# The token bias's transfer moves from the ScalarE queue to the SyncE queue, and the constants are issued right behind the first patches

## The chip, the cores and the metric

The kernel runs on one core of one Trainium2 chip, in one launch. The metric is the device time of that launch in microseconds. TensorE (PE) multiplies matrices, VectorE (DVE) and ScalarE (ACT) work elementwise and reduce, GpSimd (POOL) does the rest, and SyncE (SP) does nothing but issue transfers. ACT can issue transfers too: SP and ACT have a queue each, shown as q1 and q10 in the profile, and both feed the core's 16 DMA engines.

## The reference

The input is 64 clips of 375 times 2 samples. They are cut into overlapping patches, 4 a clip, 256 values a patch, so there are 256 tokens. Five blocks follow, with a layer norm ahead of each of the last four:

```
proj = patches @ tok_W + tok_b;  h = layernorm(proj, eps=1e-3) * gamma + beta
h = h + proxy attention(layernorm(h))      # 16 proxies, causal sum within a clip
h = h + expert retrieval(layernorm(h))     # 8 heads, top 16 of 64 keys, twice, top 16 of pairs
h = h + clip attention(layernorm(h))       # two MLPs of 512, softmax within a clip
h = h + mixture of experts(layernorm(h))   # 8 experts of 256, best two
```

The change touches only the inputs of the first line: `tok_b`, the patches, and the packed constants, which hold an identity matrix, `gamma`, `beta`, the causal mask and the proxies.

## The kernel before

The 256 tokens are two tiles of 128, t = 0 and t = 1. Each engine has one program with a fixed order written by hand, and semaphores tie the programs together. An engine that waits on a semaphore does nothing that stands behind the wait, and this holds for its DMA issues as well. PSUM has two banks `chain[t]` and six banks `wide`.

**Loads.** SP issues `tok_w` (128 partitions of 1 KB, L261), `patches[1]` (128 of 1 KB, L262), `keyw` in two halves (128 of 4 KB each, L264), `later`, `rows`, `mlpw`, and the two expert weights (L265 to L269). ACT issues `patches[0]` (L910), waits until `bias_rows` is zeroed (L911), issues the token bias, one row of 512 B, into the first row of `bias_rows` (L912), then `const` (128 of 2,116 B, L913), and then loads its activation table (L914). The wait is there because VectorE writes zeros over all of `bias_rows` (L1215), its second instruction, behind the memset of `busy` (L1214).

**Token projection.** TensorE first runs 11 matmuls on the tile `busy` (`stay_warm`, L462, called at L771). Then `token_bias(0)` (L470) puts ones @ bias_rows into `chain[0]`, and waits for the bias to land (L469). `project(0)` (L478) adds the two halves of patches @ tok_w. The same two steps follow for tile 1, where `project(1)` waits for `patches[1]` (L476). `proxy_mean` (L485) waits for `const`. Then come 3 filling matmuls, `turn_h0(0)` (L492), which transposes and scales the tile in one matmul and waits for `scaled` and `rstd_diag`, 5 filling matmuls, and `proxy_products(0)` (L516). The keys are folded at L501, among what follows, and need `keyw`.

**VectorE** goes token_stats(0) (L1242), variance(0) (L1230), token_centre(0) (L1249, waits for `const`), token_stats(1), variance(1), token_out(0) (L1257), token_centre(1), and so on. **ScalarE** goes log_var(0) (L923), inverse_std(0) (L929), spread_rstd(0) (L937, waits for `const`), log_var(1), inverse_std(1), keep_h0_t(0) (L943). So token_stats(1) on VectorE, which needs no constants, stands behind token_centre(0), which does.

**Later stages.** VectorE searches the top keys and pairs of both tiles (L1321 to L1353), and TensorE then does the MLPs and the experts (L654 to L755). Only `mlpw` and the expert weights are first used there.

Of the kernel before, what the change touches and what calls it, by code (L numbers as in the profile page):

```python
# [49 lines left out]
def build(nc, patches_in, tok_w_in, tok_b_in, const_in, later_in, rows_in, keyw_in, mlpw_in, w1_in, w2_in, out):  # L50
    with ExitStack() as ctx:
        def sb(name, shape):
            return ctx.enter_context(nc.sbuf_tensor(name, shape, F32))
# [4 lines left out]
        def sem(name):  # L58
            return ctx.enter_context(nc.semaphore(name))
# [6 lines left out]
        def nth(t, n):  # L66
# [8 lines left out]
        bias_rows = sb("bias_rows", [128, D])  # L75
# [105 lines left out]
        tok_w_s, tok_b_s, const_s, later_s, rows_s, mlpw_s, w1_s, w2_s, stored = (  # L181
            sem(n) for n in ("tok_w_in", "tok_b_in", "const_in", "later_in", "rows_in", "mlpw_in",
                             "w1_in", "w2_in", "stored"))
        consts_set, zeros_set, busy_set, bias_rows_set = (
            sem(n) for n in ("consts_set", "zeros_set", "busy_set", "bias_rows_set"))
# [73 lines left out]
        @block.sync  # L259
        def _(sp):  # L260
            sp.dma_start(tok_w[:, :, :], tok_w_in).then_inc(tok_w_s, 16)  # L261
            sp.dma_start(patches[:, 1, :, :], patches_in[1, :, :, :]).then_inc(patches_s[1], 16)  # L262
            for b in range(2):
                sp.dma_start(keyw[:, b, :, :], keyw_in[b, :, :, :]).then_inc(keyw_s[b], 16)  # L264
            sp.dma_start(later[:, :], later_in).then_inc(later_s, 16)  # L265
            sp.dma_start(rows[:, :], rows_in).then_inc(rows_s, 16)
            sp.dma_start(mlpw[:, :], mlpw_in).then_inc(mlpw_s, 16)
            sp.dma_start(w1[:, :, :, :], w1_in).then_inc(w1_s, 16)
            sp.dma_start(w2[:, :, :, :], w2_in).then_inc(w2_s, 16)  # L269
            for t in range(TILES):  # L270
                sp.wait_ge(acc_ready[t], EXPERTS)
                sp.dma_start(out[t * 128:(t + 1) * 128, :], acc[:, t, EXPERTS, :]).then_inc(stored, 16)
            sp.wait_ge(stored, 16 * TILES)
# [634 lines left out]
        @block.scalar  # L908
        def _(act):
            act.dma_start(patches[:, 0, :, :], patches_in[0, :, :, :]).then_inc(patches_s[0], 16)  # L910
            act.wait_ge(bias_rows_set, 1)  # L911
            act.dma_start(bias_rows[0:1, :], tok_b_in).then_inc(tok_b_s, 16)  # L912
            act.dma_start(const[:, :], const_in).then_inc(const_s, 16)  # L913
            nc.scalar.preload_act_table_set("natural_log_exp_and_others")  # L914

# [943 lines left out]
```

## Time and profile before

| | us |
|---|---|
| Median of 2 runs | 73.11 |
| The two runs | 71.19 and 75.04 |
| Profiled execution, its own time | 71.01 |
| Span of the profiled execution | 69.2 |
| Outside the span (71.01 less 69.2) | 1.8 |

Times in the profile count from the start of the span. "Busy" is time with work in an engine, and the chain that ended last names, step by step, what released what. PE is busy for 61.0 us (with filling matmuls), DVE for 47.8, ACT for 36.4 and POOL for 20.2. The granted clock of TensorE is 1.00 throughout. A landing is the time at which a transfer's semaphore is complete, counted from the issue.

### The profile page before, as it was taken

What the parts mean: (1) busy time and instruction counts of PE and PEld (TensorE: products, weight loads), DVE (VectorE), ACT (ScalarE), POOL (GpSimd) and SP (SyncE); (2) the same over time, 40 slices, a digit from 0 to 9 for tenths busy, and PEclk for the clock granted to TensorE, in tenths of its full rate; (3) what the DMA queues carried; (4) which work ended last, traced back from release to release, by engine and by line L of the source; (5) the groups of instructions that cost most, each with busy time, mean ns of one, the idle gap of its engine ahead of it and who ended that gap; (6) DMA issues with size and microseconds to landing.
All of it is one profiled execution on the core that took longest, in us unless ns stands there. A gap on an engine that the chain in (4) does not pass through costs nothing.

```text
span 69.2 us, 1596 instructions
## 1 busy us (share of the span) xinstructions
PE 61.0 (88%) x456; PEld 52.3 (76%) x456; DVE 47.8 (69%) x336; ACT 36.4 (53%) x122; POOL 20.2 (29%) x68
## 2 busy tenths in 40 slices
PE   3995799987979689899989998999999999999960
PEld 2694658867848466688689786699998999999950
DVE  2002785899999999999999978445442567475560
ACT  0702485475588980501626572359882557487600
POOL 6200024220350097852757798020000000000000
PEclk9999999999999999999999999999999999999999
DMA  0799999994000000000000000000000000001001
GB/s 0 244 235 362 415 422 424 417 445 180 9 0 0 0 0 0 5 5 0 0 14 0 0 0 0 0 0 0 5 0 0 0 9 0 0 0 38 0 0 38
DMA packets 1882, 5.65 MB, mean 82 GB/s; under 512 B 209, under 2 KB 1106, under 8 KB 1490
## 3 DMA queue, kind: packets, MB, share of 16 engines
q1 hardware_dynamic: 1584, 5.16, 19.4%
q10 hardware_dynamic: 290, 0.40, 1.9%
q8 instruction: 3, 0.05, 0.3%
q14 instruction: 5, 0.04, 0.2%
HBM read 5.43 MB, written 0.13 MB: 80 GB/s over the span
## 4 chain that ended last, share of the span: by engine, by line
PE 46%; DVE 34%; DMA 8%; ACT 3%; issue 3%; POOL 2%; ACTq 1%; DVEq 0%; POOLq 0%
PE wide L736 11%; PE wide L755 9%; DVE rest L1326 8%; DMA const<-const_dram 8%; DVE best L1321 6%; DVE best L1332 5%; PE wide L654 4%; PE wide L665 4%; PE wide L684 3%; DVE left L1353 2%; DVE left L1342 2%; PE wide L501 2%; PE chain L654 2%; DVE acc L1511 2%; DVE pair_top L1348 1%
## 5 line engine op out<-in xcount | busy, mean ns | idle before, releaser
L462 PE MATMUL wide<-busy 128*128 128x256 bf16 x95 | 13.8, 290 | 1.2 <-DVE busy L1214 1.2
L462 PEld LDWEIGHTS wide<-busy 128*128 128x128 bf16 x95 | 9.8, 105 | 3.2 <-DVE busy L1214 1.2
L1109 ACT ACTIVATE hid<-wide,later 128x128 f32<-128x128 f32 x32 | 9.1, 364 | 3.4 <-PE wide L736 3.4
L736 PE MATMUL wide<-xt,w 128*128 128x128 f32 x64 | 8.7, 279 | 0.0
L755 PE MATMUL wide<-w,hid 128*128 128x128 f32 x56 | 8.0, 278 | 0.0
L736 PEld LDWEIGHTS wide<-xt,w 128*128 128x128 f32 x64 | 7.9, 192 | 0.0
L755 PEld LDWEIGHTS wide<-w,hid 128*128 128x128 f32 x56 | 7.1, 192 | 0.2
L1326 DVE MATCH_REPLACE8 rest<-best,scores 128x64 f32<-128x64 f32 x32 | 6.4, 203 | 0.0
L293 POOL TENSOR_TENSOR pairs<-best 128x32 f32<-128x32 f32 (+3 forms) x20 | 4.6, 263 | 6.1 <-DVE best L1332 6.1
L1332 DVE MAX8 best<-rest 128x8 f32<-128x64 f32 x32 | 5.7, 205 | 0.0
L1321 DVE MAX8 best<-scores 128x8 f32<-128x64 f32 x32 | 5.5, 205 | 0.0
L567 PE MATMUL wide<-keymat,z_t 128*128 128x256 f32 (+1 forms) x20 | 4.6, 351 | 0.8 <-ACT keymat L978 0.7
L1511 DVE SCALAR_TENSOR_TENSOR acc<-wide,gate_w,acc 128x128 f32<-128x128 f32 x12 | 4.2, 350 | 1.2 <-PE wide L755 0.6
L985 ACT ACTIVATE scores<-wide 128x256 f32<-128x256 f32 (+1 forms) x10 | 3.4, 341 | 2.5 <-PE wide L567 2.3
L567 PEld LDWEIGHTS wide<-keymat,z_t 128*128 128x128 f32 x20 | 2.9, 191 | 1.3 <-ACT keymat L978 0.9
L923 ACT ACTIVATE lnvar<-mv,eps 128x1 f32<-128x1 f32 x8 | 2.3, 290 | 2.9 <-DVE mv L1230 2.9
L1018 ACT ACTIVATE top_exp<-top_shift,kappa 128x32 f32<-128x32 f32 (+1 forms) x6 | 2.0, 326 | 2.7 <-POOL top_shift L321 2.7
L1242 DVE BATCH_NORM_STATS2 stats<-chain 128x6 f32<-128x128 f32 x2 | 0.6, 294 | 4.1 <-PE chain L478 4.1
L654 PE MATMUL wide<-xt,mlpw 128*128 128x128 f32 x24 | 3.3, 280 | 0.0
L406 POOL TENSOR_TENSOR h_centred<-h,mv 128x128 f32<-128x128 f32 x2 | 0.8, 399 | 7.9 <-DVE mv L1230 7.9
L592 PE MATMUL chain<-const,share 128*54 128x128 f32 x20 | 2.8, 277 | 0.4 <-POOL share L341 0.3
L1342 DVE MATCH_REPLACE8 left<-pair_top,pairs 128x54 f32<-128x54 f32 x16 | 3.0, 194 | 0.0
(195 smaller groups left out, 138.3 us busy)
## 6 DMA issues: line engine op xcount, KB each, us to landing
w<-w_dram SPq DMA_DIRECT2D x2, 1024.0 KB, 11.6
mlpw<-mlpw_dram SPq DMA_DIRECT2D x1, 1280.0 KB, 8.9
keyw<-keyw_dram SPq DMA_DIRECT2D x2, 512.0 KB, 6.0
const<-const_dram ACTq DMA_DIRECT2D x1, 264.5 KB, 5.6
later<-later_dram SPq DMA_DIRECT2D x1, 176.0 KB, 6.4
patches<-patches_dram ACTq DMA_DIRECT2D x1, 128.0 KB, 2.9
tok_w<-tok_w_dram SPq DMA_DIRECT2D x1, 128.0 KB, 2.7
patches<-patches_dram SPq DMA_DIRECT2D x1, 128.0 KB, 2.7
```

Of the source, the lines that this page charges most:

```text
L293: pool.tensor_tensor(pairs[:, t, hs, at:at + ni * nj].rearrange("p h (i j) -> p h i j", j=nj), best[:, t, hs, 0, i0:i0 + ni].unsqueeze(3). ...
L462: nc.tensor.matmul(bank[:, 0:256], busy[:, 0:128], busy[:, :], start=True, stop=True)
L567: nc.tensor.matmul(score_bank[t][q][:, 0:(h1 - h0) * 2 * KEYS], z_t[:, t, :], keymat[:, h0:h1, :, :].rearrange("f h a k -> f (h a k)"), st ...
L654: last = nc.tensor.matmul(mlp_bank[t][i][:, c * 128:(c + 1) * 128], (wk1_t, we1_t)[i // 2][:, u * 128:(u + 1) * 128], xt[:, t, 0, :], star ...
L736: last = nc.tensor.matmul(hid_bank[n % len(hid_bank)][:, f * 128:(f + 1) * 128], w1[:, e, f, :], xt[:, t, 1, :], start=True, stop=True)
L755: last = nc.tensor.matmul(to[:, 0:D], hid[:, t, e, f, :], w2[:, e, f, :], start=(f == 0), stop=(f == FCH - 1))
L1109: last = nc.scalar.activation(hid[:, t, e, f, :], hid_bank[n % len(hid_bank)][:, f * 128:(f + 1) * 128], ACT.Relu, bias=b1[:, unit:unit + 1])
L1321: nc.vector.max(best[:, t, hd, a, 0:8], scores[:, t, hd, a, :]).then_inc(best8, 1)
L1326: nc.vector.match_replace(rest[:, t, hd, a, :], best[:, t, hd, a, 0:8], scores[:, t, hd, a, :], REMOVED).then_inc(rest_ready, 1)
L1332: nc.vector.max(best[:, t, hd, a, 8:16], rest[:, t, hd, a, :]).then_inc(best16, 1)
L1342: nc.vector.match_replace(left8[:, t, hd, :], pair_top[:, t, hd, 0:8], pairs[:, t, hd, :], REMOVED).then_inc(left8_ready, 1)
L1511: nc.vector.scalar_tensor_tensor(acc[:, t, e + 1, :], expert_bank[t][e][:, 0:D], gate_w[:, t, e:e + 1], before, ALU.mult, ALU.add)\
```

## The change

The wait for the zeroed `bias_rows` and the token bias's transfer leave ACT's program and go to SP's, between `tok_w` and `patches[1]`. On ACT, `const` is now issued directly behind `patches[0]`. Nothing else is touched: the same bytes are moved, and all that waits on them waits on the same semaphores.

```diff
         @block.sync
         def _(sp):
             sp.dma_start(tok_w[:, :, :], tok_w_in).then_inc(tok_w_s, 16)
+            sp.wait_ge(bias_rows_set, 1)
+            sp.dma_start(bias_rows[0:1, :], tok_b_in).then_inc(tok_b_s, 16)
             sp.dma_start(patches[:, 1, :, :], patches_in[1, :, :, :]).then_inc(patches_s[1], 16)
...
         @block.scalar
         def _(act):
             act.dma_start(patches[:, 0, :, :], patches_in[0, :, :, :]).then_inc(patches_s[0], 16)
-            act.wait_ge(bias_rows_set, 1)
-            act.dma_start(bias_rows[0:1, :], tok_b_in).then_inc(tok_b_s, 16)
             act.dma_start(const[:, :], const_in).then_inc(const_s, 16)
             nc.scalar.preload_act_table_set("natural_log_exp_and_others")
```

## Rows read from the trace of the kernel before

**Rows 1.** The page: its head, and the chain that ended last, by engine
```profile
span 69.2 us, 1596 instructions
...
PE 46%; DVE 34%; DMA 8%; ACT 3%; issue 3%; POOL 2%; ACTq 1%; DVEq 0%; POOLq 0%
```

**Rows 2.** The chain that ended last, in order: start us, us, what
```profile
1.29 0.49 ACTq L912
...
1.81 5.55 DMA const<-const_dram
...
9.03 0.40 PE chain L516 x2
...
14.33 0.56 DVE best L1321 x4
```

**Rows 3.** Timeline of SP and then ACT: start us, us, queue, line, transfer
```profile
0.72 0.38 SPq L261 DMA_DIRECT2D tok_w<-tok_w_dram  x1
1.16 0.43 SPq L262 DMA_DIRECT2D patches<-patches_dram  x1
1.63 0.90 SPq L264 DMA_DIRECT2D keyw<-keyw_dram  x2
...
0.72 0.40 ACTq L910 DMA_DIRECT2D patches<-patches_dram  x1
...
1.81 0.35 ACTq L913 DMA_DIRECT2D const<-const_dram  x1
```

**Rows 4.** Timeline of VectorE; in brackets its idle time before, and the releaser
```profile
1.09 0.17 DVE L1215 MEMSET bias_rows<- 128x128 f32 x1
...
5.64 0.18 DVE L1230 BATCH_NORM_AGGREGATE mv<-stats 128x2 f32<-128x6 f32 x1
7.39 0.35 DVE L1249 SCALAR_TENSOR_TENSOR scaled<-chain,mv,const 128x128 f32<-128x128 f32 x1 [1.56 <-DMA const<-const_dram]
7.65 0.29 DVE L1242 BATCH_NORM_STATS2 stats<-chain 128x6 f32<-128x128 f32 x1
...
12.65 0.26 DVE L1397 TENSOR_REDUCE up_sum<-rows 128x1 f32<-128x128 f32 x1
```

**Rows 5.** Timeline of ScalarE, with the same brackets
```profile
6.25 0.20 ACT L929 ACTIVATE rstd<-lnvar 128x1 f32<-128x1 f32 x1
7.38 0.40 ACT L937 ACTIVATE rstd_diag<-const,rstd 128x128 f32<-128x128 f32 x1 [0.93 <-DMA const<-const_dram]
8.19 0.29 ACT L923 ACTIVATE lnvar<-mv,eps 128x1 f32<-128x1 f32 x1 [0.41 <-DVE mv L1230]
...
8.63 0.35 ACT L943 ACTIVATE h_t<-chain,const 128x128 f32<-128x128 f32 x1
```

**Rows 6.** Timeline of TensorE's weight loads, then of its matmuls
```profile
3.62 0.50 PEld L470 LDWEIGHTS chain<-bias_rows,ones 128*128 128x128 f32 x2 [0.40 <-issue]
...
5.28 0.69 PEld L478 LDWEIGHTS chain<-tok_w,patches 128*128 128x128 f32 x4
...
7.90 0.30 PEld L492 LDWEIGHTS chain<-rstd_diag,scaled 128*128 128x128 f32 x2
...
5.49 0.68 PE L478 MATMUL chain<-tok_w,patches 128*128 128x128 f32 x4
7.41 0.40 PE L485 MATMUL wide<-const,ones 128*128 128x16 f32 x2 [1.24 <-DMA const<-const_dram]
...
10.12 0.38 PE L501 MATMUL wide<-keyw 128*128 128x128 f32 x1
```

**Rows 7.** The page's DMA issues: size each, median us from issue to landing
```profile
patches<-patches_dram ACTq DMA_DIRECT2D x1, 128.0 KB, 2.9
...
patches<-patches_dram SPq DMA_DIRECT2D x1, 128.0 KB, 2.7
rows<-rows_dram SPq DMA_DIRECT2D x1, 128.0 KB, 6.3
```

**Rows 8.** The tile keyw: landings of its two halves
```profile
DMA to landing us min/median/max: 5.6/6.0/6.4
```

**Rows 9.** Windows: busy of PE, PEld, DVE, ACT, POOL, then granted clock, DMA share, GB/s
```profile
3.50:5.50 2.00, 2.00 (x10) 1.88 (x10) 0.19 (x1) 0.00 (x0) 0.00 (x0) 1.00 0.93 250
```

## The prediction

> **What bounds the kernel now.** I read the chain of waits first, from its end back to its start. The page splits it by engine [rows 1]: TensorE and VectorE hold 80%, and one entry does not belong to an engine at all, the DMA with 8%. In order of time that entry is a single piece [rows 2]: the transfer of the constants, 5.55 us from its issue at 1.81 to its landing at 7.36. Ahead of it in the chain stands the issue of the token bias on ACT's queue, 0.49 us from 1.29. Behind it the chain goes on with TensorE's first proxy product at 9.03 and VectorE's search from 14.33, which is one engine's work without a gap worth naming. So a delay or a gain in the first 7.4 us is handed on whole, unless some other wait is already nearly as late. The next views are therefore the timelines of the engines around 7.4: VectorE waited 1.56 us for the constants, having had the statistics of tile 0 since 5.82 [rows 4]; ScalarE waited 0.93 us, having had the inverse deviation since 6.45 [rows 5]; TensorE waited 1.24 us, its second projection having ended at 6.17 [rows 6]. These three differ, and what comes second decides how much of the constants' lead can be kept.
>
> **The change, step by step.** *ACT's queue.* It is free at 1.12 (0.72 + 0.40), and the row of the constants would start some 0.04 later, as SP's issues follow one another (0.72 + 0.38 = 1.10, next at 1.16) [rows 3]. So the constants go out at 1.16 in place of 1.81, 0.65 us earlier: 0.49 is the bias's issue and the rest is the wait for the zeroing.
>
> *SP's queue.* It is free at 1.10. The zeroing ends at 1.26 [rows 4] and the bias's issue began at 1.29 on ACT [rows 2], 0.03 later. I put it at 1.29 on SP too. With its 0.49 us and a step of 0.03, patches[1] goes out at 1.81 in place of 1.16 [rows 3]. Everything behind it on SP, keyw twice, later, rows, mlpw and two expert weights, is 0.65 us later too. Nobody else is queued behind SP's wait.
>
> *The bias itself* is issued at the same time and follows a transfer of 128 KB as before, tok_w in place of patches[0]. No row gives its landing. TensorE's first bias weights were loaded at 3.62 [rows 6], so it had landed by then; earlier than that gives nothing, since the eleven filling matmuls last until about then. Its ends are 0 and, if it lands only as its neighbour did with the longest time of the small transfers (1.29 + 2.9 = 4.19, from [rows 7]), 0.57 us lost for all that follows. It has the same moment of issue, so I take 0 and keep 0.57 for the range.
>
> *Landing of the constants.* One end is the pure shift: the same 5.55 us, so 6.71. The other end is that of a small transfer, 1.16 + 2.9 = 4.06 [rows 7], which 264.5 KB behind 128 KB cannot reach at the rate seen, 250 GB/s from 3.5 to 5.5 [rows 9]. In between I use an observation. Before, the constants (128 pieces of 2,116 B) ran beside keyw's first half (128 pieces of 4 KB), and the two landed together: 1.81 + 5.55 = 7.36 against 1.63 + 5.6 = 7.2 [rows 2, 3, 8]. That looks like piece against piece in turn. Now the constants run beside patches[1], 128 pieces of 1 KB. The two hold 128 + 264.5 KB = 402,000 bytes, which at 250 GB/s [rows 9] take 1.6 us. They start where the first patches end, about 0.6 us before those land at 3.62 (the 0.6 is my estimate), so about 3.1. Add 1.6 and another 0.6: both land near 5.3. I take 5.3 for the constants and keep 6.71 for the range.
>
> *Landing of patches[1].* By the same estimate 5.3. The other two values are the pure shift, 1.81 + 2.7 = 4.5 [rows 7], and a time as long as keyw's first half had beside the constants, 1.81 + 5.6 = 7.4 [rows 8]. TensorE loads its first weights of the second projection at 5.28 [rows 6], so at 5.3 it costs about nothing, and up to there the cover is 0.77 us.
>
> *What is late next.* The chain ran from the constants over scaled(0) at 7.39 to the statistics of tile 1 at 7.65 [rows 4], 0.26 later because VectorE has them in this order, then over variance, log and exponential to keep_h0_t(0) at 8.63 [rows 5] and the proxy product at 9.03 [rows 2]. The statistics of tile 1 need three things: the second projection, that ends at 5.49 + 0.68 = 6.17, or 0.89 after its first weights; scaled(0) before it; and VectorE. They can start at the latest of 6.21 (the projection), the landing of the constants + 0.29, and the landing of patches[1] + 0.93. With 5.3 for both this is 6.23, so 7.65 - 6.23 = **1.42 us** earlier. That is an upper bound, for ScalarE comes next. spread_rstd(0) can start at 6.25 + 0.24 = 6.49 (rows of dependent work of one engine follow at its length plus 0.04), not at 7.38: **0.89 us** earlier. log_var(1) started at 8.19 after an idle 0.41 [rows 5]; that slack goes. ScalarE is free for it at about 6.86, which is 1.33 earlier. And keep_h0_t(0) needs turn_h0(0) from TensorE, whose weight loads began at 7.90, behind three filling matmuls, not at once when rstd_diag was there (7.78) [rows 5, 6]. Now rstd_diag is there at 6.89, the weights go at 6.93, and its end is some 0.5 us later, at 7.43. keep_h0_t(0) can then start at 7.45 in place of 8.63, **1.18 us** earlier. The first proxy product follows. The gain of the stage is the smallest of these at the point where the paths join: 1.18.
>
> *Behind the stage.* The later transfers, 0.65 us later each, have cover. keyw's first half landed at 7.2 and would land at 7.9 at the latest by shift, while its first use goes from 10.12 to 8.94 [rows 3, 6, 8]: 1.0 us is left. rows landed near 9.4 (SP's issues come every 0.5 us, so it was issued near 3.05, plus 6.3 [rows 7]) and would land near 10.0, while its use goes from 12.65 to 11.5 [rows 4]: 1.4 left. mlpw and the expert weights are first used in the second half of the span. All this work costs 0 while that cover holds. The activation table of ACT is loaded 0.65 us earlier, under the same transfers, and was never waited for: 0.
>
> *The sum.* 71.01 - 1.18 = 69.8 for an execution like the profiled one; I take off a little less, 1.1, for the few hundredths that the joins of three engines usually cost, and forecast **69.9**. The median of the two runs shown is 73.11, but they are 71.19 and 75.04, so the profiled execution stands beside the quick one and the median stands for neither. In numbers I give 70.0, half of the 0.18 us between 71.19 and 71.01 being added.
>
> **A rule that speaks against it.** The rows say that two transfers on two queues end together when they run side by side. The Trainium skill, page "DMA: Bandwidth & Descriptors", section "Issuing engines are not separate DMA queues", says that all queues share the same 16 engines, so a second queue only saves issue time. By that rule alone the gain would be the issue time, 0.65 us, and the sum 70.4; that is rival A, and the trace so far agrees with the sharing, not with a gain limited to 0.65.
>
> **The rivals.** *A, the constants only keep their lead.* The DMA engines are the limit and the constants still take 5.55 us. They land at 6.71, scaled(0) and then the statistics of tile 1 start at 7.00, 0.65 us earlier: 70.4. For it: the DMA share is 0.93 from 3.5 to 5.5 [rows 9]. Against: keyw, which took the larger half beside them, comes 0.65 later and now behind patches[1].
>
> *B, patches[1] becomes the wait.* It goes out 0.65 us later and now meets the constants, whose pieces are twice as large. If it takes keyw's 5.6 us it lands at 7.4; the second projection then ends at 8.3 and the statistics of tile 1 start at 8.33 in place of 7.65, 0.68 us later: 71.7, slower than before. It decides against the change from a landing of 6.72 (7.65 - 0.93), that is 4.9 us after issue. Against it: patches[1] and tok_w landed in 2.7 us on this queue and patches[0] in 2.9 beside them [rows 7]. The skill's same page, section "Queues, rings and completion order", adds that an increment of a semaphore lands only behind all earlier writes of its DMA engine, across queues, which would tie patches[1] to the constants; by that the two land together, as I take it.
>
> *C, all of VectorE's wait comes back.* ScalarE's and TensorE's steps pack more closely than I reckon, 1.56 us: 69.45, which is 2.2%.
>
> *D, the gain is not handed on.* VectorE's search starts earlier but a wait inside it that is late anyway, such as for ScalarE's copies of the scores, takes it up: 71.0. Against it: no transfer and no fixed time ends a wait there [rows 2].
>
> **How the numbers follow.** Forecast 0.55, A 0.17, B 0.08, C 0.10, D 0.10. A change of 2% is 1.4 us, about what a measurement of this kernel can tell from none; forecast, A, B and D all lie within it. Of the three executions seen, one is 4 us above the other two, so a comparison of few runs can come out on either side: I move 0.17 of the within cases to faster (most of the forecast is over 1.5% already) and 0.06 to slower. This gives faster 0.27, within 0.66, slower 0.07. The range goes from 69.3, C less the scatter of 0.18, to 72.0, B with the same and a little for a median into which a slow run falls; what lies outside is a loss by the bias and by patches[1] together, and a median pulled up further.
>
> **What the profile will show.** The constants issued at 1.16 and landed near 5.3, not in the chain any more; the bias and patches[1] issued by SP at 1.29 and 1.81; TensorE's first bias weights at 3.62 as before; statistics of tile 1 near 6.2; rstd_diag at 6.5; keep_h0_t(0) near 7.45; the proxy product near 7.85; the search from 13.1. Rival A shows as VectorE idle before scaled(0) until 6.7; B as a TensorE gap before L478; D as a search that begins 1.1 us earlier and ends less than that. I am wrong if TensorE's first bias weights come later than 3.7, or if the constants land later than 5.9.

## The result, and the profile after

| | before | changed |
|---|---|---|
| Median of all executions, us | 73.55 (10) | 69.93 (11) |
| Lowest to highest, us | 70.98 to 75.97 | 69.49 to 71.03 |
| Ratio of the quick executions of both | | 0.9827, interval 0.9784 to 0.9871 |
| Profiled execution, us | 71.01 | 70.20 |
| Its span, us | 69.2 | 68.3 |

The ratio compares only the quick executions of each kernel (for the kernel before those near 71.1 us), which is why it says 1.7% while the medians of all executions lie 3.6 us (4.9%) apart; an experiment below shows where that difference comes from. The forecast of 70.0 us is 0.07 us from the median. But it was set beside a median of 73.11, 3.1 us higher, as if the whole distance were the change's, and this distance was not what the ratio then measured.

The chain of waits after the change, in order (start us, us, what), to be held against [rows 2]:

```profile
1.28 2.60 DMA bias_rows<-tok_b_dram
...
4.02 0.76 PE chain L472 x2
4.79 0.55 PE chain L480 x4
...
8.15 0.31 PE chain L518 x2
...
13.37 0.56 DVE best L1321 x4
```

The constants are gone from it. In their place stands the token bias, from its issue at 1.28 to its landing at 3.88, and TensorE's two steps of the projection. The proxy product begins at 8.15 in the chain (its first matmul starts at 8.07), where it was at 9.03, and the search at 13.37, where it was at 14.33. That is 0.88 and 0.96 us; the span is 0.9 shorter. What was won in front is handed on.

The queues of SP and ACT, answering [rows 3] (start us, us, queue, line, transfer):

```profile
0.72 0.38 SPq L261 DMA_DIRECT2D tok_w<-tok_w_dram  x1
1.28 0.31 SPq L263 DMA_DIRECT2D bias_rows<-tok_b_dram  x1
1.65 0.35 SPq L264 DMA_DIRECT2D patches<-patches_dram  x1
2.04 0.90 SPq L266 DMA_DIRECT2D keyw<-keyw_dram  x2
...
1.15 0.46 ACTq L913 DMA_DIRECT2D const<-const_dram  x1
```

The constants go out 0.66 us earlier. SP loses only 0.49 us on patches[1] and 0.41 on keyw, since the bias's issue takes 0.31 us there and not 0.49. The landings, answering [rows 7] (size, us from issue to landing):

```profile
const<-const_dram ACTq DMA_DIRECT2D x1, 264.5 KB, 3.3
...
patches<-patches_dram ACTq DMA_DIRECT2D x1, 128.0 KB, 3.1
...
patches<-patches_dram SPq DMA_DIRECT2D x1, 128.0 KB, 3.2
```

The constants need 3.3 us in place of 5.55 and land at about 4.45, before anything can use them. VectorE and ScalarE, answering [rows 4, 5]:

```profile
5.37 0.30 DVE L1242 BATCH_NORM_STATS2 stats<-chain 128x6 f32<-128x128 f32 x1 [4.11 <-PE chain L480]
...
6.00 0.35 DVE L1249 SCALAR_TENSOR_TENSOR scaled<-chain,mv,const 128x128 f32<-128x128 f32 x1
6.27 0.29 DVE L1242 BATCH_NORM_STATS2 stats<-chain 128x6 f32<-128x128 f32 x1
```
```profile
6.60 0.40 ACT L937 ACTIVATE rstd_diag<-const,rstd 128x128 f32<-128x128 f32 x1
...
7.65 0.37 ACT L943 ACTIVATE h_t<-chain,const 128x128 f32<-128x128 f32 x1 [0.22 <-PE chain L494]
```

No wait for the constants is left. The statistics of tile 1 start 1.38 us earlier, rstd_diag 0.78, keep_h0_t(0) 0.98. TensorE's matmuls, answering [rows 6]:

```profile
4.02 0.76 PE L472 MATMUL chain<-bias_rows,ones 128*128 128x128 f32 x2 [0.32 <-DMA bias_rows<-tok_b_dram]
4.58 0.75 PE L480 MATMUL chain<-tok_w,patches 128*128 128x128 f32 x4
...
5.39 0.61 PE L480 MATMUL chain<-tok_w,patches 128*128 128x128 f32 x4
...
7.15 0.46 PE L494 MATMUL chain<-rstd_diag,scaled 128*128 128x128 f32 x2 [0.69 <-ACT rstd_diag L937]
```

The same two projections in the kernel before:

```profile
3.65 0.77 PE L470 MATMUL chain<-bias_rows,ones 128*128 128x128 f32 x2
4.21 1.06 PE L478 MATMUL chain<-tok_w,patches 128*128 128x128 f32 x4
```

TensorE starts the projection 0.37 us later than before, but these four matmuls last 0.75 us together where they lasted 1.06. A step is the time from the start of one matmul to the start of the next. In the changed kernel TensorE changed from steps of 0.21 us to steps of 0.11 at about 4.8, in the kernel before at about 5.5. The two step lengths are those of its two levels, 1.2 and 2.4 GHz. The views print a granted clock of 1.00 for the time ahead of this as well, since the trace's clock record only begins there (at 4.86 us in the changed kernel, at 5.63 before); up to that point the steps show the level and the granted clock does not.

### The profile page after: what moved, and what is told of

Its sections match the earlier page's. It is cut to its first block, busy times and chain, and to the rows that moved or that the text cites. A ratio compares the mean times of both kernels' runs of the same rounds, so it can differ in the third digit from the quotient of the medians.

```text
span 68.3 us, 1596 instructions
## 1 busy us (share of the span) xinstructions
PE 60.3 (88%) x456; PEld 51.7 (76%) x456; DVE 47.8 (70%) x336; ACT 36.3 (53%) x122; POOL 20.2 (30%) x68
## 4 chain that ended last, share of the span: by engine, by line
PE 50%; DVE 35%; DMA 4%; issue 3%; ACT 3%; POOL 2%; DVEq 0%; ACTq 0%; POOLq 0%
PE wide L738 11%; PE wide L757 9%; DVE rest L1326 9%; DVE best L1321 6%; DVE best L1332 5%; PE wide L656 4%; PE wide L667 4%; DMA bias_rows<-tok_b_dram 4%; PE wide L686 3%; DVE left L1353 2%; DVE left L1342 2%; PE wide L503 2%; PE chain L656 2%; DVE acc L1511 2%; DVE pair_top L1348 1%
## 5 line engine op out<-in xcount | busy, mean ns | idle before, releaser
L1353 DVE MATCH_REPLACE8 left<-pair_top,left 128x54 f32<-128x54 f32 x16 | 3.1, 199 | 0.0
```

## The experiments

**Theory 1**: the gain comes from the constants, which land earlier because they go out ahead of keyw. **Rival**: taking the bias off ACT's queue, or keyw's delay, is what does it. After the first four runs a **theory 2** was added: an idle stretch of TensorE also costs, since its matmuls then keep, or fall back to, the lower clock. The runs came in three groups of four, each on a chip of its own (the second run of SP's half belongs to the third group), and each ratio is against the kernel before on the same chip. The ratios of the first two groups are soft: they rest on two and three executions of the kernel before, and one in each group had a granted clock of 0.976 (72.14 and 72.04 us, against 71.26 to 71.55 for the others), which makes the ratios some tenths of a per cent too low.

**ACT's half alone.**

```diff
             act.dma_start(patches[:, 0, :, :], patches_in[0, :, :, :]).then_inc(patches_s[0], 16)
-            act.wait_ge(bias_rows_set, 1)
-            act.dma_start(bias_rows[0:1, :], tok_b_in).then_inc(tok_b_s, 16)
             act.dma_start(const[:, :], const_in).then_inc(const_s, 16)
+            act.wait_ge(bias_rows_set, 1)
+            act.dma_start(bias_rows[0:1, :], tok_b_in).then_inc(tok_b_s, 16)
```

> ACT's half of the change alone: the constants go out right behind the first patches, and the wait and the token bias behind them, still on ACT. SP is as before, so patches[1] goes out at 1.16 and keyw at 1.63. Theory 1 (constants gain by starting ahead of keyw, whoever issues the bias): they land near 4.5 to 5, less than 4 us after issue. Rival (they gain only because keyw is later too): they keep 5.5 us and land at 6.7. The bias goes out near 1.65, 0.37 later than in the changed kernel, so both expect TensorE's first bias matmul near 4.3 in place of 4.02, and by theory 1 a time 0 to 0.3 us above the changed kernel's: ratio to before 0.983 to 0.987. By the rival about 0.991.

Measured: 71.58 us median of 4, ratio 0.9935 (0.9734 to 1.0136). Its landings, and its chain:

```profile
const<-const_dram ACTq DMA_DIRECT2D x1, 264.5 KB, 3.5
```
```profile
1.65 2.88 DMA bias_rows<-tok_b_dram
4.53 0.14 issue
4.66 0.77 PE chain L470 x2
5.43 0.85 PE chain L478 x4
```

The constants landed 3.5 us after issue with keyw on its old schedule: theory 1's forecast of less than 4 us holds, and the rival's 5.5 fails. The forecast of the time failed: the median was 1.5 us above the 70.11 of the changed kernel's repeat (on another chip), and the ratio is 0.0108 above 0.9827, not 0 to 0.004, though its interval is too wide to tell these apart. The single execution of the kernel before with the full clock on this chip took 71.41 us, and this kernel's went from 70.77 to 72.14: early constants alone did not visibly shorten it. The bias landed at 4.53, TensorE stood idle for 0.96 us, and then every matmul until after 10 took the long step:

```profile
6.50 1.06 PE L478 MATMUL chain<-tok_w,patches 128*128 128x128 f32 x4
...
8.66 1.27 PE L462 MATMUL wide<-busy 128*128 128x256 bf16 x5
```

The five fillers take 1.27 us here and 0.71 in the changed kernel. This is what gave rise to theory 2.

**SP's half alone.** ACT waits with the constants until GpSimd's third large memset is done.

```diff
+            act.wait_ge(zeros_set, 3)
             act.dma_start(const[:, :], const_in).then_inc(const_s, 16)
```

> SP's half alone: the bias goes by SP and keyw is 0.4 later, but ACT waits with the constants until GpSimd's third large memset is done, near 1.8, as late as before. Theory 1 (the head start of the constants does it): they land past 6, VectorE waits again, ratio 0.99 to 1.0. Rival (keyw's delay does it, or fewer transfers ahead on ACT's queue): they land by 5.4 and the ratio is 0.983, as with the whole change.

> SP's half of the change alone once more: the bias by SP, the constants held back until about 1.84 on ACT. In the first look the constants landed only at 9.0 then. Theory 1 (the constants gain by going out ahead of keyw): landing past 6.5, the fast executions at 71.2 to 71.6, ratio 1.0 or above. Rival (taking the bias off ACT's queue is enough): 70.1, 0.98.

Measured: 73.75 us median of 4 in the first run and 73.42 of 6 in the second. The second has a ratio of 1.0257 (1.01 to 1.0414), which says little: five of its six executions had a granted clock of 0.93 to 0.98 (72.77 to 76.57 us), and a ratio that high can only come from these. The one with the full clock took 71.27 us, as long as the kernel before's four (71.00 to 71.88), and within the 71.2 to 71.6 that theory 1 forecast; the rival's 70.1 failed. The second's constants:

```profile
const<-const_dram ACTq DMA_DIRECT2D x1, 264.5 KB, 5.8
```
```profile
7.65 0.35 DVE L1250 SCALAR_TENSOR_TENSOR scaled<-chain,mv,const 128x128 f32<-128x128 f32 x1 [1.98 <-DMA const<-const_dram]
...
7.67 0.40 PE L487 MATMUL wide<-const,ones 128*128 128x16 f32 x2 [1.41 <-DMA const<-const_dram]
```

The bias's move and keyw's delay are there, the early issue is not, and the constants need 5.8 us. Together with the first experiment this settles which half the landing needs: 3.5 us with ACT's half alone, 5.8 with SP's half alone, 3.3 with both, 5.55 with neither. Theory 1 in its literal form, "ahead of keyw", is not enough: here the constants were issued at 1.84, still 0.2 us ahead of keyw's first half (2.04). The trace's records of single packets say what differs. In the changed kernel the 128 pieces of the constants moved from 2.67 to 4.02 us, and keyw's first piece only at 3.79; with ACT's half alone 2.81 to 4.25, with keyw from 4.02. In the kernel before they moved from 3.51 to 6.75, with keyw's first half moving from 3.28 to 6.07; here from 3.22 to 7.06, with keyw from 3.96. So the constants land early when nearly all of their pieces have moved before keyw's 4 KB pieces begin.

In the first run the constants landed only at 9.0, and its windows show what an idle TensorE can lead to (busy of PE, PEld, DVE, ACT and POOL, then granted clock, DMA share, GB/s):

```profile
6.00:8.00 2.00, 0.35 (x4) 0.16 (x2) 0.00 (x0) 0.00 (x0) 0.00 (x0) 0.91 0.98 347
8.00:10.00 2.00, 0.92 (x5) 0.80 (x6) 0.90 (x4) 0.53 (x2) 0.00 (x0) 0.50 1.09 416
10.00:16.00 6.00, 6.00 (x27) 4.41 (x26) 2.88 (x16) 2.85 (x13) 1.20 (x3) 0.50 1.01 425
```

TensorE was busy for 0.35 of 2 us, waiting for the constants, and the granted clock fell to 0.50, that is from 2.4 to 1.2 GHz (at 7.6, with TensorE idle since 6.35). It stayed there until 17.9, although TensorE was busy without a break from 9.1 on. The execution took 76.0 us.

**The bias behind patches[1] on SP.**

```diff
             sp.dma_start(tok_w[:, :, :], tok_w_in).then_inc(tok_w_s, 16)
-            sp.wait_ge(bias_rows_set, 1)
-            sp.dma_start(bias_rows[0:1, :], tok_b_in).then_inc(tok_b_s, 16)
             sp.dma_start(patches[:, 1, :, :], patches_in[1, :, :, :]).then_inc(patches_s[1], 16)
+            sp.wait_ge(bias_rows_set, 1)
+            sp.dma_start(bias_rows[0:1, :], tok_b_in).then_inc(tok_b_s, 16)
```

> As the changed kernel, with the bias behind patches[1] on SP and not ahead of it: patches[1] out at 1.16, bias near 1.63. The theory that the bias's landing sets TensorE's start expects it to land 0.3 later than in the changed kernel, at 4.2 to 4.3, and the time 0 to 0.3 us longer than the changed kernel's (ratio 0.983 to 0.988). The rival that patches[0], not the bias, sets the start, or that a faster clocked TensorE makes it up, expects no difference (0.983).

Measured: 71.17 us median of 4, ratio 0.9933 (0.9788 to 1.0078). The bias landed at 4.58, later than forecast, and TensorE began at 4.72 after 1.02 us idle. The statistics of tile 1 started at 7.66. Of the 1.4 us against the changed kernel's 6.27, some 0.7 is the later start; the rest is that the two tiles' matmuls then take the long step to the end. The forecast of at most 0.3 us more than the changed kernel failed, and so did the rival's of no difference.

**The bias as one row**, without its wait.

```diff
-            sp.wait_ge(bias_rows_set, 1)
...
-                nc.tensor.matmul(chain[t][:, 0:D], ones[:, :], bias_rows[:, :], start=True, stop=False)
+                nc.tensor.matmul(chain[t][:, 0:D], ones[0:1, :], bias_rows[0:1, :], start=True, stop=False)
...
-            dve.memset(bias_rows[:, :], 0.0).then_inc(bias_rows_set, 1)
```

> As the changed kernel, but the bias is multiplied as one row (one partition of ones, one of bias_rows), so the zeroing of bias_rows and SP's wait for it go, and the bias is issued at about 1.15 in place of 1.28. If the bias's landing follows its issue, TensorE starts 0.13 us earlier, near 3.9, and the time is 0.1 us below the changed kernel's, ratio 0.981. If the landing is set by the 128 KB ahead of it on the queue, no change: 0.983.

Measured: 71.75 us median of 4, ratio 0.9995 (0.985 to 1.014). Both expectations fail. The bias was early enough for a start at 3.63, without an idle stretch, but the projection's four matmuls lasted 1.22 us and five fillers still 1.27:

```profile
3.63 0.79 PE L471 MATMUL chain<-bias_rows,ones 1*128 1x128 f32 x2
4.36 1.22 PE L479 MATMUL chain<-tok_w,patches 128*128 128x128 f32 x4
...
8.55 1.27 PE L463 MATMUL wide<-busy 128*128 128x256 bf16 x5
```

A matmul that uses one row of the array took as long as one that uses 128 (0.42 us each), the steps at each switch to or from it were 0.35 to 0.38 us in place of 0.21, and the long steps lasted until after 10. Whether the one row itself keeps the clock low or the pauses around it do, no run shows; theory 2 in its plain form does not cover this run, which had no idle stretch.

**The changed kernel again, and three numbers of fillers beside it.**

```diff
             pe.wait_ge(busy_set, 1)
-            stay_warm(11)
+            stay_warm(13)
             token_bias(0)
```

The diff is the second of the three; the first has no edit, and the third has 7 in place of 13.

> The changed kernel once more, as the reference for the three beside it. In its first profile the matmuls of TensorE took steps of 0.21 us until 4.8 and of 0.11 us from then on (before the change until 5.5); where the bias came 0.7 us later, the slow steps lasted until 8.5 or 10.2, and the time was about 1 us longer. Expected as measured first, ratio 0.983, fast steps from 5 on.

> The changed kernel with 13 filling matmuls in front of the token bias in place of 11, so that TensorE does not stand idle for the 0.32 us until the bias lands. Theory 2 (an idle stretch there puts off TensorE's fast steps): fast steps no later than in the changed kernel, time equal to it or up to 0.3 us below. Rival (the fillers only delay the bias's matmul): 0.1 us above.

> The changed kernel with 7 filling matmuls in place of 11: TensorE ends them at 2.85 and stands idle for some 1.2 us, but the bias and the patches land exactly as before, so no data is later. Theory 2: the fast steps come later, past 7, and the time is 0.7 to 1.5 us above the changed kernel's, ratio 0.993 to 1.004. Rival (the landing of the bias alone counts): no change, 0.983.

Measured: with 11, 70.11 us median of 6, ratio 0.9739 (0.9612 to 0.9867); with 13, 70.31 us of 4 (70.15 to 70.45), 0.9817 (0.9745 to 0.9889); with 7, 71.0 us of 4, 0.9892 (0.9756 to 1.0029). With seven fillers the median is 0.9 us higher, within theory 2's 0.7 to 1.5, though the bias landed at 3.30, no later, and TensorE began its matmul at 3.44, even earlier than with 11, after 0.59 us idle where 1.2 had been expected. The intervals of the two ratios overlap, and two of the changed kernel's six executions here took 71.42 and 71.85 us at a granted clock of 1.00, as long as those with seven fillers (70.54 to 72.62). So the difference is seen in the profiles more clearly than in the times. TensorE with 7 and then with 13:

```profile
3.44 0.77 PE L472 MATMUL chain<-bias_rows,ones 128*128 128x128 f32 x2 [0.59 <-DMA bias_rows<-tok_b_dram]
...
8.01 1.27 PE L464 MATMUL wide<-busy 128*128 128x256 bf16 x5
9.08 0.45 PE L518 MATMUL chain<-proxy_c,h_t 128*128 128x16 f32 x2
```
```profile
3.92 0.64 PE L472 MATMUL chain<-bias_rows,ones 128*128 128x128 f32 x2
...
7.52 0.71 PE L464 MATMUL wide<-busy 128*128 128x256 bf16 x5
8.14 0.39 PE L518 MATMUL chain<-proxy_c,h_t 128*128 128x16 f32 x2
```

The kernel with 7 is 0.48 us ahead at the bias and 0.94 behind at the proxy product; its long steps lasted until about 10. Thirteen fillers are within 0.2 us of eleven: the forecast "equal or up to 0.3 below" was not met, and its short steps came at about 6.8, later than the 4.8 and 4.3 of the changed kernel's two profiles, without an idle stretch. So the idle stretch is not all that sets the moment.

The repeat of the changed kernel shows the other transfer at work. Here the bias landed at 3.56 but patches[1] only at 5.79:

```profile
1.65 4.14 DMA patches<-patches_dram
5.79 0.04 issue
5.83 0.73 PE chain L480 x4
```

TensorE waited 0.72 us for it, and the statistics of tile 1 started at 6.58. That is rival B's wait, short of the landing of 6.72 at which it would have turned the change into a loss. The profiled execution still took 70.25 us; its short steps came at 4.3.

**The late bias with the idle stretch filled.** The kernel with the bias behind patches[1], and this:

```diff
-            stay_warm(11)
+            stay_warm(15)
```

> The kernel with the bias behind patches[1], and 15 fillers in place of 11, so that the idle 1.0 us before the late bias is filled. Theory 2: the late bias itself costs only its 0.7 us of landing or less, since TensorE runs in fast steps from 6 on: 70.2 to 70.6 against 71.2 without the fillers. Rival (the landing alone counts): the same 71.2.

Measured: 70.67 us median of 4, ratio 0.9885 (0.9784 to 0.9987). The bias landed at 4.74 and TensorE began at 4.88, later than in the run without the fillers, yet the statistics of tile 1 started at 6.76 in place of 7.66. The ratio went from 0.9933 to 0.9885 and the median from 71.17 to 70.67, by four matmuls of filling work; the two ran on different chips and the intervals overlap, so this is a hint and not a proof. In the profiles the short steps came at 5.0 with the fillers and at 8.5 without. The forecast of 70.2 to 70.6 was missed by 0.07.

**The kernel before with its idle stretch filled.**

```diff
             project(1)
+            stay_warm(10)
             proxy_mean()
```

> The kernel before, with 10 filling matmuls between the second projection and the wait for the constants, so that TensorE is not idle there from 6.2 to 7.4. The data comes as before and the constants still land near 7.4. Theory 2 (part of the change's gain is TensorE running on without an idle stretch): the search starts at 14.3 as before, the fast executions stay within 0.3 us of before (71.2), but the granted clock stays at 1.00 in all executions and the median falls from 73 towards 71.5. Rival (the constants are all): nothing moves, ratio 1.0, and executions with a granted clock of 0.93 to 0.98 are as frequent as before.

Measured: 71.37 us median of 12, ratio 1.0013 (0.9954 to 1.0072); the kernel before, beside it, 74.24 us of 18. The granted clock of the whole span, by execution:

```
kernel before, same chip    1.00 in  4 of 18; 0.93 to 0.98 in 14 (72.6 to 76.6 us)
before, idle stretch filled 1.00 in 11 of 12; 0.954 in 1 (75.4 us)
changed kernel, two chips    0.997 or more in all 18
```

Twelve executions of the two candidates below, whose constants go out early too, ran on the same chip and had 0.999 or more. In the profile of the filled kernel the constants landed later than before, at 8.02 and not at the 7.4 expected. VectorE waited 2.24 us for them, the search began at 14.98, and TensorE was still idle for 0.75 us behind the ten fillers, in place of 1.24:

```profile
8.04 0.35 DVE L1250 SCALAR_TENSOR_TENSOR scaled<-chain,mv,const 128x128 f32<-128x128 f32 x1 [2.24 <-DMA const<-const_dram]
```

The filling work computes nothing. With the full clock an execution takes as long as one of the kernel before, and yet the median is 2.9 us lower, because the clock falls in 1 of 12 executions and no longer in 14 of 18. Theory 2's forecast of the times held but for that one execution, and the rival's, that executions of a lower clock stay as frequent, failed. This is the one comparison in which both kernels ran side by side with enough executions for the difference to stand clear of chance.

**Two candidates.** The bias issued behind patches[1] on SP and multiplied last, with 13 fillers ahead (the diff leaves out the moved transfer, and that the first matmul of the projection now opens the sum); and the changed kernel with 13 fillers ahead and 6 behind the proxy mean.

```diff
-            stay_warm(11)
-            token_bias(0)
+            stay_warm(13)
             project(0)
-            token_bias(1)
+            token_bias(0)
             project(1)
+            token_bias(1)
```

> A candidate: patches[1] is issued before the bias, and the bias is multiplied as the last addend of each tile, not as the first, behind 13 fillers. The first projection then waits only for tok_w and patches[0], landed by 3.9, and the bias, landed by 4.75, comes just in time. If the landings of bias and patches[1] are the last waits of this stage, the statistics of tile 1 start near 6.2 to 6.7 in every run, and the time is 69.8 to 70.2 (the changed kernel 70.1). If the order of the queue matters more, nothing is won against it.

```diff
-            stay_warm(11)
+            stay_warm(13)
...
             proxy_mean()
-            stay_warm(3)
+            stay_warm(6)
```

> The changed kernel with 13 fillers ahead of the bias and 6 in place of 3 behind the proxy mean, which fills part of the 0.69 us in which TensorE waits for rstd_diag. If TensorE's steadiness is all that was missing, the time is that of 13 fillers alone (70.3) or 0.1 to 0.2 better. If the three fillers stand in the way of turn_h0, 0.1 to 0.3 worse.

Measured: 70.28 us of 6, ratio 0.9848 (0.9776 to 0.9921), and 70.15 us of 6, 0.9837 (0.9774 to 0.9901). Neither is below the changed kernel's 0.9827 and 0.9739. The first kept its promise on the data, the statistics of tile 1 started at 6.37 with the bias landed at 4.32, but not on the time (69.8 to 70.2 was forecast). The two kernels with 13 fillers ahead of the bias are the evenest, 70.01 to 70.39 for the second candidate and 70.15 to 70.45 for 13 fillers alone, while the changed kernel's repeat went from 69.74 to 71.85; with four and six executions this may be chance.

## Why the prediction was right or wrong, point by point

**What bounds the kernel: right.** The constants' transfer left the chain and the time fell by what the front of the kernel won, 0.9 us of span in the profile. Rival D, that a wait in the search takes the gain up, did not happen: the search began 0.96 us earlier. Rival C, all of VectorE's 1.56 us, did not either.

**ACT's and SP's issues: right**, with SP's loss 0.16 us (patches[1]) to 0.24 us (keyw) smaller, because a 512 B transfer took 0.31 us to issue there.

**Landing of the constants: right side, and still too careful.** 5.3 was forecast and about 4.45 measured; both are ahead of all their users, so the difference was worth nothing. The estimate let the pieces start near 3.1 and share the rate with patches[1]; they moved from 2.67 to 4.02. Patches[1] landed at 4.83, where 5.3 was forecast. Rival A, 6.71, did not happen. The page of the Trainium skill that gave rival A ("DMA: Bandwidth & Descriptors", section "Issuing engines are not separate DMA queues") says that the transfers of all issuing engines interleave on the same DMA engines, and the trace before agrees, with the constants' pieces moving from 3.51 to 6.75 and keyw's from 3.28 to 6.07. But 0.66 us of issue time became 2.9 us of landing. The packet records put this down to the constants having moved before keyw's 4 KB pieces began; no run varied the size of the pieces by itself.

**The bias at 0: wrong, and hidden.** The prediction called itself wrong if TensorE's first bias weights came later than 3.7, and they came at 3.99. The bias landed at 3.88 and TensorE started 0.37 us later, inside the 0.57 kept as the bound. How far the move to SP caused this is not shown: in the repeat, with the same issue at 1.28, the bias landed at 3.56 and TensorE started at 3.69, as before. The projection of tile 0 still ended only 0.06 us later, since TensorE's short steps came at 4.8 in place of 5.5, which is luck as far as the prediction goes: it had no term for that. Where the bias came 0.7 us later still, the profiles show the long steps until 8.5 and 10, and executions of 70.8 to 72.1 us.

**What comes second: mostly right.** Statistics of tile 1 at 6.27 (6.23 forecast), rstd_diag at 6.60 (6.49), keep_h0_t(0) at 7.65 (7.45), the product near 8.1 (7.85), the search at 13.37 (13.1). The gain of the stage was 0.98 at keep_h0_t(0), not 1.18. Of the missing 0.2, 0.06 is the late bias, 0.05 is a wider step on ScalarE (0.29 us from exponential to rstd_diag, not the 0.24 taken), and the rest lies in TensorE's start on rstd_diag (weights at 7.12, 0.52 after rstd_diag's start, 0.44 taken).

**The later transfers: right.** Nobody waited for keyw or rows.

**The failed step is the comparison with the median.** Against its own execution the sum was 1.1 us; the profiled executions lie 0.81 us apart (71.01 and 70.20), and the quick ones of both kernels 1.23 (1.73% of 71.1). So the size of the sum was right. The few hundredths allowed for the joins of three engines were 0.2 us, as said above. But the prediction named 73.11 as standing for neither run and then left the change to be read as 70.0 against it, 3.1 us or 4.3%, of which the ratio shows 1.7%. It took 75.04 for scatter that could fall on either side. It was not: of these two kernels only the one before has executions above 72.5 us. On the chip where it ran 18 times, 14 had a granted clock of 0.93 to 0.98 and took 72.6 to 76.6 us; with filling work in the stretch in which TensorE waits for the constants this was 1 of 12, and in the changed kernel none of 18. So the change does two things: it shortens the quick executions by 1.2 us, with the constants earlier and TensorE's short steps earlier too, and it removes the idle stretch that let the clock fall in most executions of the kernel before. The second has no term and no rival in the prediction, although the wait of 1.24 us [rows 6] stood there.

**The chances.** The chance of 0.66 for "within 2%" was right by the ratio, and too high by what the medians of all executions say. The sum behind it is off by 0.01: 0.90 less 0.17 and 0.06 is 0.67, and slower is 0.06. That the median came out at 69.93, beside the 70.0 forecast, is in part luck: the profiled execution took 70.20, with 0.2 us lost in the stage that the sum did not reckon.

**Open.** What in an execution decides whether the clock falls is not settled, and the kernel before was never profiled in an execution in which it fell. Nor is it settled why the short steps come at 4.8 in one profile and at 6.8 and 7.0 in two others with steadier work. Of the fourteen profiles, the three with TensorE idle for 0.59 to 1.02 us ahead of the bias have the short steps at 8.5 to 10.2, and the ten others with 128-row matmuls at 4.2 to 7.0. That fits theory 2; but each kernel but the changed one and SP's half has one profile, and the rival, that the moment varies by execution whatever the kernel does, would take several profiles of one kernel to exclude. How much of the 1.2 us comes from the constants' landing and how much from the earlier short steps is not separated.

## What to carry to other kernels

Put the transfer that many engines wait for at the head of its queue, early enough that it has moved before the large ones begin; 0.66 us of issue time was 2.9 us of landing here. Look at every idle stretch of TensorE in the start-up, even where the wait there seems to cost nothing more than itself, and try filling it with work that needs no data: in the kernel before this took 2.9 us off the median and nothing off the quick executions, and in front of the bias two more fillers gave nothing. When executions of one kernel scatter by several per cent, ask for the granted clock of each before taking it for noise, and say which executions a forecast is meant against.

## What the runs showed of the hardware that was not expected

A granted clock that fell in a stretch with TensorE busy for 0.35 of 2 us stayed at 0.50 for some 10 us, although TensorE was busy again after the first 1.5; this is the one fall seen in detail, in the first run of SP's half. The Trainium skill, page "TensorE: Matmul & The Clock Gate", section "Part 1: The HAM clock gate (the "warmup" mystery)", says that the default state is throttled and that activity releases it; the steps of 0.21 us at the start of every profile agree.

The time from issue to landing of the same transfer varied more than assumed: the constants 3.0 to 4.0 us in the kernels that issue them at 1.15, patches[1] 2.7 to 4.1 us, the 512 B of the bias 1.9 to 3.1 us, with an issue of about 0.31 us on SP and about 0.5 on ACT. The smallest transfer of all can take as long as one of 128 KB.
